# Zero products in the prologue, an earlier low part, and another PSUM bank for the attention output

### What is the reference?

```python
x = x + attn(layernorm(x), Wq, Wk, Wv, Wo)        # x: (8, 128, 256); 16 heads, 4 kv heads, ALiBi, causal
x = x + xattn(layernorm(x), k, skip, ctx, ctx, 8) # causal convolution of v*ctx, gated by ctx, summed
x = x + ffn(layernorm(x), w1, w2, w3)             # 8-bit groups of activations, sign weights, silu gate

def attn(x, ...):
    q, k, v = x @ Wq, x @ Wk, x @ Wv
    q, k = rope(q), rope(k)
    w = softmax(q @ k.T / 4 + alibi + causal)     # per head
    return (w @ v) @ Wo
```

### Which lines change?

Four edits. Fifteen products of a zero tile (`keep_warm`, 512 columns each, results never read) are put at six places of the prologue on PE. The middle parts of sequence 2 go ahead of the first exp on ACT; on DVE its low parts go ahead of a copy, and in the loop the low parts go behind the second maxima, while in step 1 `rope(3)` and the statistics of sequences 6 and 7 go behind the first maxima. Transposed output and projection of sequences 1 to 7 go into `pproj` and no longer `pacc`, and the waits follow: `values(b)` waits from b = 2 on for `pv_ready` (the evacuation of the values before), no longer for `x2_ready` (the residual add that read the projection from `pacc`).

```diff
--- before.py
+++ after.py
@@ -231,6 +231,9 @@
         def qkv_bank(b):
             return pacc if b in (1, 3, 5) else pproj
 
+        def out_bank(b):
+            return pproj if b else pacc
+
         def gate_banks(b):
             return duo if b == 0 else ring[:, 2:4, :]
 
@@ -392,10 +395,12 @@
             def values(b):
                 u = b % 2
                 pe.wait_ge(sem("vaug_ready"), b + 1)
-                if b >= 1:
-                    pe.wait_ge(sem("x2_ready"), b)
+                if b == 0:
+                    pe.wait_ge(sem("raw_ready"), 6)
+                elif b == 1:
+                    pe.wait_ge(sem("x2_ready"), 1)
                 else:
-                    pe.wait_ge(sem("raw_ready"), 6)
+                    pe.wait_ge(sem("pv_ready"), b)
                 pe.wait_ge(sem("exp_done"), 2 * (b + 1))
                 for g in range(NKV):
                     last = mm(pacc[g * VC:(g + 1) * VC, :], vaug[:, b % NV, g, :],
@@ -416,8 +421,12 @@
             def t_a(b):
                 u = b % 2
                 pe.wait_ge(sem("at_ready"), b + 1)
+                if b == 1:
+                    pe.wait_ge(sem("raw_ready"), B)
+                elif b:
+                    pe.wait_ge(sem("x2_ready"), b)
                 for k in range(CK):
-                    last = tr(pacc[:, k * P:(k + 1) * P], at[:, u, k * P:(k + 1) * P], ident)
+                    last = tr(out_bank(b)[:, k * P:(k + 1) * P], at[:, u, k * P:(k + 1) * P], ident)
                 last.then_inc(sem("atT_ps"), 1)
 
             def project(b):
@@ -426,7 +435,7 @@
                 if b == 0:
                     pe.wait_ge(sem("wo_in"), 16)
                 for k in range(CK):
-                    last = mm(pacc[:, 0:C], atT[:, u, k, :], wo_s[:, k, :], start=(k == 0), stop=(k == CK - 1))
+                    last = mm(out_bank(b)[:, 0:C], atT[:, u, k, :], wo_s[:, k, :], start=(k == 0), stop=(k == CK - 1))
                 last.then_inc(sem("proj_ps"), 1)
 
             def t_v(b):
@@ -464,18 +473,25 @@
             pe.wait_ge(sem("table_in"), 16)
             qkv(2)
             qkv(3)
+            keep_warm(ring[:, 3, :], 3)
             qkv(4)
+            keep_warm(ring[:, 3, :], 2)
             t_q(0, 0)
             t_k(0)
+            keep_warm(ring[:, 3, :], 2)
             t_q(0, 1)
             scores(0, 0)
             scores(0, 1)
             qkv(5)
             t_q(1, 0)
             t_k(1)
+            pe.wait_ge(sem("raw_ready"), 5)
+            keep_warm(pproj, 2)
             t_m(0, 0)
+            keep_warm(pproj, 2)
             scores_t(0, 0)
             t_q(1, 1)
+            keep_warm(pproj, 4)
             for s in range(1, B):
                 scores(s, 0)
                 t_m(s - 1, 1)
@@ -516,7 +532,7 @@
                 pe.wait_ge(sem("oT_ready"), (NPAIR // 2, NPAIR + 1)[b // HB])
                 pe.wait_ge(sem("skip_ready"), (b // HB + 1) * SHARES)
                 if b < HB:
-                    pe.wait_ge(sem("at_ready"), B)
+                    pe.wait_ge(sem("x2_ready"), B)
                 else:
                     pe.wait_ge(sem("gate_ready"), 1)
                 rows = pair_bank(b // 2)[:, (b % 2) * C:(b % 2 + 1) * C]
@@ -726,7 +742,7 @@
                 act.wait_ge(sem("atT_ps"), b + 1)
                 if b >= 2:
                     act.wait_ge(sem("proj_ps"), b - 1)
-                copy(atT[:, u, :, :].rearrange("p k t -> p (k t)"), pacc[:, 0:C]).then_inc(sem("atT_ready"), 1)
+                copy(atT[:, u, :, :].rearrange("p k t -> p (k t)"), out_bank(b)[:, 0:C]).then_inc(sem("atT_ready"), 1)
 
             def e_v(b):
                 act.wait_ge(sem("vT_ps"), b + 1)
@@ -752,9 +768,9 @@
             hi_parts(2)
             e_k(1)
             e_m(0, 0)
+            mids(2)
             exps(0, 0)
             e_qkv(5)
-            mids(2)
             for s in range(1, B):
                 e_m(s - 1, 1)
                 at_step(hi_parts, s + 2)
@@ -966,7 +982,7 @@
             def residual2(b):
                 u = b % 2
                 wait("proj_ps", b + 1)
-                tt(xs[:, b, :], pacc[:, 0:C], xs[:, b, :], ALU.add).then_inc(sem("x2_ready"), 1)
+                tt(xs[:, b, :], out_bank(b)[:, 0:C], xs[:, b, :], ALU.add).then_inc(sem("x2_ready"), 1)
 
             def moments2(b):
                 u = b % 2
@@ -1031,20 +1047,21 @@
             rests(2)
             e_q(1, 0)
             maxima(0, 1)
+            lows(2)
             e_q(1, 1)
-            lows(2)
-            rope(3)
-            stats1_of(6, 7)
-            moments1(4)
             for s in range(1, B):
                 maxima(s, 0)
+                if s == 1:
+                    rope(3)
+                    stats1_of(6, 7)
+                    moments1(4)
                 at_step(normalise, s - 2)
                 at_step(moments2, s - 3)
                 at_step(rests, s + 2)
                 at_step(norm2, s - 3)
-                at_step(lows, s + 2)
                 at_step(residual2, s - 2)
                 maxima(s, 1)
+                at_step(lows, s + 2)
                 at_step(rope, s + 3)
             ts(neg_ident_bf[:, :], ident, -1.0, None, ALU.mult).then_inc(sem("neg_ready"), 1)
             moments2(B - 3)
```

### What does the profiler show before the change?

How to read it: one execution, slowest core, us unless ns; L and a number is a source line. 1 busy time by engine, 2 the same in 40 slices (tenths; PEclk the granted TensorE clock), 3 DMA queues, 4 the chain that set the end, 5 groups by cost and what they waited for, 6 DMA issues and landing times.

```text
span 214.5 us, 3626 instructions
## 1 busy us (share of the span) xinstructions
PE 189.2 (88%) x1228; PEld 120.7 (56%) x1234; DVE 168.9 (79%) x320; ACT 105.5 (49%) x205; POOL 96.3 (45%) x148
## 2 busy tenths in 40 slices
PE   7788679899889997899998999967877899999994
PEld 2445334455444653476876888854534556666662
DVE  0667881948988768748798999998898899786993
ACT  2378446568567543531129800305154797557551
POOL 5278140303462325464799998920323625332000
PEclk9999955999999999999999999999999999999999
DMA  6999550623606540001232332200000000000002
GB/s 198 344 414 387 164 108 17 122 53 72 108 19 122 28 97 0 5 24 49 73 94 75 100 103 66 85 23 0 0 0 3 3 24 28 23 1 24 28 0 73
DMA packets 25937, 16.95 MB, mean 79 GB/s; under 512 B 16448, under 2 KB 24768, under 8 KB 25920
## 3 DMA queue, kind: packets, MB, share of 16 engines
q1 hardware_dynamic: 25776, 16.19, 27.7%
q10 hardware_dynamic: 144, 0.53, 0.7%
HBM read 11.74 MB, written 1.05 MB: 60 GB/s over the span
## 4 chain that ended last, share of the span: by engine, by line
PE 39%; DVE 34%; issue 13%; POOL 6%; ACT 3%; DMA 2%; SPq 0%; DVEq 0%; POOLq 0%; ACTq 0%
DVE z L1002 4%; PE ring L573 4%; DVE oT L1005 4%; PE ring L450 4%; PE ring L452 3%; PE ring L451 3%; PE pacc L401 3%; DVE nmax L939 3%; DVE ham L1115 3%; DVE pT L1128 2%; PE pacc L429 2%; DMA xs<-x 2%; POOL rot_b L1274 2%; DVE kv L1163 2%; PE ring L364 2%
## 5 line engine op out<-in xcount | busy, mean ns | idle before, releaser
L1311 POOL TENSOR_TENSOR kv<-vT,cT 128x512 f32<-128x512 f32 x32 | 33.6, 1066 | 3.3 <-PE ring L452 3.3
L1393 POOL TENSOR_TENSOR hv<-pT,hrc 128x1024 f32<-128x1024 f32 x6 | 11.4, 1902 | 35.4 <-DVE htop L1137 35.4
L939 DVE TENSOR_REDUCE nmax<-ring 128x8 f32<-128x1024 f32 x16 | 19.5, 1220 | 5.0 <-PE ring L366 5.0
L450 PE MATMUL ring<-kv,toep 128*128 128x256 f32 x64 | 19.9, 393 | 2.7 <-DVE z L1002 1.8
L1002 DVE TENSOR_TENSOR z<-ring,cT 128x1024 f32<-128x1024 f32 (+1 forms) x17 | 19.6, 1151 | 1.0 <-PE ring L452 1.0
L1005 DVE TENSOR_REDUCE oT<-z 128x128 f32<-128x1024 f32 (+1 forms) x17 | 19.7, 1157 | 0.6
L451 PE MATMUL ring<-kv,toep 128*128 128x256 f32 x64 | 19.0, 379 | 0.0
L452 PE MATMUL ring<-kv,toep 128*128 128x256 f32 x64 | 19.0, 379 | 0.0
L715 ACT ACTIVATE pT<-ring 128x1024 f32<-128x1024 f32 x16 | 16.4, 1025 | 4.3 <-PE ring L388 4.3
L1300 POOL TENSOR_TENSOR rs<-ve,half_neg 128x1 f32<-128x1 f32 x8 | 4.9, 617 | 24.0 <-DVE ve L978 24.0
L1128 DVE SCALAR_TENSOR_TENSOR pT<-ring,sw,pT 128x1024 f32<-128x1024 f32 x8 | 10.2, 1280 | 6.1 <-PE ring L573 4.7
(11 more groups left out here) (184 smaller groups left out, 476.2 us busy)
## 6 DMA issues: line engine op xcount, KB each, us to landing
toep<-filt SPq DMA_DIRECT2D x32, 128.0 KB, 2.0
cT<-ctx_g SPq DMA_DIRECT2D x2, 512.0 KB, 7.9
w1f<-w1t SPq DMA_DIRECT2D x1, 1024.0 KB, 10.2
w2f<-w2t SPq DMA_DIRECT2D x1, 1024.0 KB, 12.3
w3f<-w3t SPq DMA_DIRECT2D x1, 1024.0 KB, 14.8
out<-res SPq DMA_DIRECT2D x8, 128.0 KB, 1.7
tab<-table ACTq DMA_DIRECT2D x1, 522.0 KB, 4.4
kv<-x_t SPq DMA_DIRECT2D x2, 256.0 KB, 5.4
```

The costliest lines, as they stand in the source:

```text
L450: mm(ring[:, slot, C:2 * C], toep[:, t % U, P:C], kvs[:, 0, :], start=True, stop=False)
L939: V.tensor_reduce(nmax[:, u, heads], ring[:, 2 * r:2 * r + 2, :].rearrange("p g (i k) -> p (g i) k", i=GRP), AX.X, ALU.max, negate=True).t ...
L1311: Q.tensor_tensor(kv[:, t % NSLOT, :, :, :], vi, cj, ALU.mult).then_inc(sem("kv_ready"), 1)
L1393: Q.tensor_tensor(split(hv[:, u, :], NF), split(hid[:, u, :], NF), over(hrc[:, u, :], QG), ALU.mult)\
```

### How long did it take before?

| what | value |
|---|---|
| median of 3 runs (range) | 216.85 us (216.04 to 216.9) |
| the profiled execution's own time | 216.29 us |
| its span in the profile | 214.5 us |
| mean granted TensorE clock | 0.976 of full |
| PE busy | 189.2 us (88%) |
| DVE busy | 168.9 us (79%) |
| ACT busy | 105.5 us (49%) |
| POOL busy | 96.3 us (45%) |

### Faster or slower?

Change in run time: -1.4%.

In six executions the changed kernel took 213.98 us in the median (212.58 to 217.13), beside 216.44 us (215.61 to 217.0) for the kernel before. The ratio is 0.986, with a 95% interval of 0.9827 to 0.9894. The comparison leaves out executions more than 1.5% above the fastest of their kernel, here two of the six.

| execution of the changed kernel | 1 | 2 | 3 | 4 | 5 | 6 |
|---|---|---|---|---|---|---|
| time, us | 217.13 | 214.05 | 212.58 | 212.66 | 216.26 | 213.91 |
| mean granted clock | 0.976 | 0.992 | 1.0 | 1.0 | 0.984 | 0.992 |

A forecast was written before the change was run, and what follows sets the result against it. The prediction took TensorE's half clock from 26.5 to 36.5 us, in the chain of waits, as the largest cost. Its terms, 2.0 - 0.3 + 0.8 + 1.4 = 3.9 us off 216.85, gave 212.9 us, range 209.8 to 216.3.

The forecast's parts named there:

- The clock of the prologue: Prologue, 26.5 to 36.5 us: zero products keep TensorE at full clock, worth some 2.0 us on the chain of waits.
- Zero products past their gaps: Prologue: a few zero products run past the gaps they fill, costing about 0.3 us.
- The order: First maxima of step 1, behind rope addition and statistics: new order worth about 1.1 us, counted as 0.8.
- The bank: Loop: new bank removes values' wait, about 0.55 us a step, 2.7 us in five steps; half counted, 1.4 us.
- way to the other side: Half clock only comes later, zero products cost time, DVE's maxima 0.3 us a step later: near 218.5 us; slower 0.07.

### Why was the prediction right in its time and wrong in its reasons?

**The measured outcome and its main cause.** The kernel became 1.4% faster: 3 us by the ratio, 2.5 us between the medians. The main cause is the order of ScalarE and VectorE in the prologue. With the zero products in and the outputs in the old PSUM bank, the time was 0.9992 of before (0.9959 to 1.0024) in the old orders and 0.9902 (0.9866 to 0.9938) in the new ones. ScalarE makes the middle parts of sequence 2 ahead of the first exp, so VectorE has its low parts done at 25.46 us and no longer at 28.11. Rope, statistics and the first maxima of step 1 stood behind them, and TensorE behind the maxima. With the new orders alone, without zero products and with the old bank, the prologue (first maxima of step 0 to second of step 1) took 12.52 us, against 16.71. Of these 4.19 us, 1.88 lie ahead of the first maxima of step 1, 0.56 between them and the transpose of their parts, and 1.75 behind it, where the four q, k, v products of sequence 6 took 1.51 us at full clock and no longer 2.88 at half. The zero products alone left the prologue at 15.99 us.

How much of this reaches the end hangs on half clock in the loop. The new orders alone ended at 0.996 of before. Of some 4 us won by the whole change, 3.5 us are left in the fifth step of the loop, and the two executions without any half clock took 212.6 us, 3.8 us below before; no execution of before whose clock is on record ran at full clock, so these 3.8 us hold some clock too. At a mean clock of 0.991 or 0.992 the kernel before took 215.1 to 215.5 us (once 216.05), with the zero products alone 215.2 to 215.4, with the orders alone 214.1 to 214.2, and with the whole change 213.9 and 214.05.

**The clock of the prologue, counted as 2.0 us: the step that failed first.** The prediction took the half clock from 26.5 to 36.5 us for a cost that the zero products would remove. Its price was near: 1.75 us was won behind the transpose once the clock stayed full. What failed is what would keep it full. With the zero products alone, TensorE ran into a wait of 2.41 us for the parts of the maxima and fell to half clock after it, from about 32 to 35.5 us. The second maxima of step 1 came 0.88 us earlier, the profiled execution lost that again to half clock from 86.7 to 90.1 us, and the kernel was not faster (0.9992). The zero products fill gaps ahead of 27 us; the 2.41 us wait lay behind them and was VectorE's to close. With the orders changed, the clock stayed full up to 58 us without the fifteen zero products, in the two executions profiled, although TensorE was busy 2.88 of the 4 us from 22 to 26, hardly more than the 2.78 of before. So the idle time that the prediction blamed did not decide it alone; what does is not shown. The busy time of 8.86 of 10 us misled as well: at half clock the wait for the parts of these maxima was 0.75 us, at full clock 2.41.

**Zero products past their gaps, counted as a cost of 0.3 us.** With the zero products alone the scores of step 1 began at 26.45 us, before at 26.54. No such cost is seen.

**The order, counted as 0.8 us: the term that was mis-sized.** Up to the transpose of the first maxima's parts the orders won 2.44 us (1.88 and 0.56), three times the 0.8. The prediction saw rope and statistics ahead of the maxima and priced that half. With rope and statistics put back in front and all else as in the changed kernel, the prologue lengthened by 0.34 us only, so the early middle and low parts alone bring most of it. Moving rope and statistics alone was not tried. It overlooked that the low parts at 27.55 us had themselves waited 0.91 us for ScalarE, and that ScalarE had the middle parts behind an exp of 1.02 us which itself waited for TensorE. Moving the middle and low parts let the whole row run while VectorE would have waited for scores. The end time is another matter: with rope and statistics put back the kernel ended at 0.9952 of before, against 0.986, with half clock in the loop from 67.8 to 71.2 and from 84.8 to 91.7 us in the profiled execution. Why the loop had it more often is open.

**The bank, counted as 1.4 us in the loop: wrong place.** The wait of values for the residual add, about 0.55 us a step, did go. Yet the steps stayed at 8.7 to 8.8 us, with the bank and without it, and TensorE now waits 0.74 us for the parts of the first maxima. The wait had been slack, that is, something else would have held the second maxima just as long: with the new bank but the low parts where they were, the second maxima still came 6.17 us after the first, as before, since VectorE itself had low parts and residual add to do ahead of them. Moving the low parts brought them to 5.82 us and the next first maxima to 2.96 us in place of 2.54. What sets the 8.7 us of a whole step, a chain that passes through both engines, was not isolated. The bank was worth about 0.4 us at equal clock, at the single place behind the loop where the last values had waited for the residual add (95.42 us with the old bank, 95.03 with the new one).

**What took part of it back.** The prediction named a half clock that only comes later, as its way to the other side, and that way was partly taken. Executions of the changed kernel at mean clocks of 1.0, 0.992, 0.984 and 0.976 took 212.6, 214.0, 216.3 and 217.1 us. The profiled one falls to half clock at about 66.5 and at 84 us, each time behind a stretch of the loop where TensorE waited 0.4 to 0.9 us at a time for VectorE, and loses 1.6 and 2.7 us of its lead. Such a wait alone doesn't decide it: from 82 to 84 us TensorE was busy 0.69 of 2 us and half clock followed, while with the old bank it was busy 0.68 of the same 2 us and the clock stayed full. This is also where the zero products seem to earn something. Without them and with all else changed, the mean clock was 0.983 in ten executions and the ratio 0.992; with them it was 0.991 in six and 0.986. With the old bank the ratios were 0.996 without and 0.990 with them. Each of these ratios has an interval of about 0.0035 to either side, so the two pairs point the same way and neither alone is firm. Why zero products up to 27 us should change the clock beyond 58 us stays open.

The Trainium skill, in "TensorE: Matmul & The Clock Gate", section "What's actually happening", says that the point at which the clock changes level varies, and that one kernel ran a different number of its first matmuls at the low clock in different runs. These runs agree that it varies from run to run: one and the same program was granted a mean clock of 1.0 twice and 0.976 once in six executions, 4.5 us apart.

So the predicted 212.9 us came near the measured 213.98 us in part by luck. The prologue was counted as 2.5 us and gave 4.1 (16.71 less 12.58), the loop was counted as 1.4 us and gave nothing but about 0.4 at its end, and the half clock in the loop, which took up to 4.5 us of one execution and nothing of two, was not in the sum.

### What carries over to other kernels?

A low clock is first a symptom: before filling gaps ahead of it, look at what TensorE would wait for at full clock, and close that wait at the engine that causes it. Here that kept the prologue's clock full in the profiled executions and did not keep the loop's. When an operation in a row of in-order work is late, follow its own wait over to the other engine; the cheapest move may be there, a few short instructions ahead of one long one. A wait that can be removed without shortening the step comes back as another wait: here 0.56 us for the residual add became 0.74 us for the parts of the maxima.

### What did the runs show of the hardware?

- The mean clock alone does not order the times. Of the kernel before, executions at a mean clock of 0.975 to 0.976 took 215.8 to 216.6 us and those at 0.984 took 216.75 to 217.3 us. The profiled one, at 0.976, had all of it in the prologue. Half clock at a costlier place in those at 0.984 would explain it, but none of them was profiled.
- Two short VectorE operations of 128x8, a cast and a subtraction, took 0.17 us each as a rule, and 0.47 and 0.44 us where they ran beside GpSimd's rope products (at 29.42 us of the kernel with rope put back). In the traces of before and after, all that overlap a GpSimd product took longer, up to 0.98 us (the subtraction at 83.95 us of before), and all others 0.17. The Trainium skill, in the "GPSIMD Engine Reference", section "1. Specifications", says that GpSimd shares its SBUF interfaces with VectorE, with contention for VectorE instructions in a two-port mode or with two SBUF inputs. The traces agree for the subtraction, which has two SBUF inputs and took 0.27 us more.
- The twelve zero products at the very start took 4.4 to 5.3 us in the eight profiled executions, whose code is the same there, and the first q, k, v products began at 8.36 to 9.19 us. That is up to 0.8 us between runs before anything of the change.
